# Cross-attention and mixture-of-experts block: ScalarE scales the context rows back, and the front stage is put in another order

## Chip, cores, metric

One core of one Trainium2 chip. The metric is the device time of one execution in microseconds (us), taken as the median of the runs.

## The reference, cut to what matters

x and the context are (4, 1024, 1024) in float32. Two quantised operands are multiplied, then a mixture of experts follows.

```
xq = quant_dequant per row and 128 columns of layernorm(x)      # scale = 448 / max|x|, rounded to fp8
wq = quant_dequant per 128x128 block of the context
x  = x + einsum('emk,enk->emn', xq, wq)
x  = x + moe(layernorm(x))   # router, 8 of 32 experts a token, and a shared expert, all in float32
```

The kernel computes both parts in float32: rounding to fp8 is done by adding and subtracting a power of two that depends on the value's exponent, and every large product is made of three fp32r products of a high and a low part.

## The kernel before, in words

The work falls into two stages. The **front stage** normalises, quantises and multiplies: 32 row tiles of 128 rows (four batches of 8), and 32 context tiles of 128 context rows, whose columns must be transposed to be the moving operand. The **expert stage** then runs some 330 tiles of 128 tokens through gate, up and down products.

The front stage is software-pipelined by hand. A loop over steps s (from -2 to 43) is unrolled on every engine, and each engine has its own fixed list of pieces for a step: `step_act` (L674) on ScalarE, `step_dve` (L926) on VectorE, the loops at L443 for GpSimd, L1305 for TensorE and L329 for the SP queue. Each list names a piece and the tile that it takes, as a lag behind s: `context_max(s)`, `context_scales(s - 1)`, `attend(s - 10, 0)`. Nothing is reordered at run time: an engine waits where its list waits. In this text "step s" is an engine's pass through its list for that s.

A context tile c goes through these pieces. VectorE takes the largest absolute values of its 8 column blocks (`context_max`, L831). TensorE, VectorE and TensorE again spread the largest over the rows (`context_max`, `context_max_all`: a reduction L838 and a copy L840). `context_scales` (L842) makes the reciprocal (`cinv`) and the scale back (`cscale`). ScalarE multiplies the tile by `cinv` in 8 instructions (`context_quotient`, L622). VectorE builds the rounding constant in two passes (`context_step`, L805 and L853). GpSimd adds and subtracts it (`context_sum` L406, `context_round` L410, which writes bf16). TensorE transposes the rounded tile in bf16 (`context_turn`, L1258), ScalarE copies it out of PSUM (`context_out`, L617), GpSimd multiplies it by `cscale` into SBUF (`context_dequant`, L415), ScalarE makes the high part (`early_hi`, `late_hi`) and VectorE the low part (`early_lo` L817, `late_lo` L825), both from SBUF. The first four tiles of a batch are split tile by tile, in part, and the rest of the batch in eight wide pieces.

A row tile t goes through: `row_moments` (VectorE), `centred` (ScalarE), `row_max` and `row_scales` (VectorE), `scaled` (GpSimd), `row_step` (VectorE), `row_sum` and `row_round` (GpSimd), `back` (ScalarE, 8 instructions), `rows_turn` (TensorE), `rows_hi` (ScalarE), `rows_lo` (VectorE), `attend` (TensorE, two halves of 24 products), `residual` (VectorE), `x1_moments`, `variances`, `root`, `inverse_roots` (VectorE, with the root on ScalarE), `norm` (ScalarE), `norm_turn`, `norm_out` and `logits`. `inverse_roots` (L876) serves `row_scales` and `norm`.

The SP queue carries the loads and stores of this stage, in the order of its own loop: `norm_store` writes the normalised rows to `tokens`, `ctx_load`, `x1_store`, `res_load` and `x_load` follow. At steps 35 and 36 it starts the loads of the first two sets of expert weights (`shared_set`, 2 MB each, L342 and L345). `norm(t)` on ScalarE waits until `norm_store(t - 1)` has landed (L654).

## Time and profile before

| what | value |
|---|---|
| median of three runs | 6451.64 us (6447.31 to 6451.77) |
| the profiled execution's own time | 6447.19 us |
| its span | 6445.6 us |
| TensorE busy | 6182.8 us, 96% |
| VectorE busy | 2524.1 us, 39% |
| ScalarE busy | 1948.7 us, 30% |
| GpSimd busy | 3046.2 us, 47% |
| mean granted TensorE clock | 0.984 of full speed |

How to read it: busy time is a mean over two stages with different limits, so the share of the whole says little about the front stage. A line number in a row is that of the listing above. In a row of the timeline the columns are start, length, engine, line, operation, output and inputs, how many instructions are merged (x8), and in brackets the idle time before it and what ended it. The granted clock of TensorE is 1.00 at 2.4 GHz and 0.50 at 1.2 GHz.

### The profile page before, as it was taken

The numbers are of one execution on the slowest core, as the hardware profiler recorded it, in microseconds if no ns is written. First come the engines' busy times: TensorE is split into PE (matmuls) and PEld (weight loads), VectorE is DVE, ScalarE is ACT, GpSimd is POOL, SyncE is SP. The second block draws the span as 40 slices with busy tenths as digits, with TensorE's granted clock in tenths as the row PEclk, the third lists the DMA queues.
The fourth block names the chain that finished last, engine by engine and source line by source line (L and its number), as shares of the span: only waits on it lengthen the run. The fifth ranks groups of instructions, "written<-read, shape, count | busy, mean of one in ns | idle before, by whom it ended". The sixth has DMA issues, their size and how long they took to land.

```text
span 6445.6 us, 95507 instructions
## 1 busy us (share of the span) xinstructions
PE 6182.8 (96%) x28267; PEld 5116.3 (79%) x28269; DVE 2524.1 (39%) x3529; ACT 1948.7 (30%) x3291; POOL 3046.2 (47%) x2793
## 2 busy tenths in 40 slices
PE   2778999999999999999999999999999999999998
PEld 2667777888878888888888888888888888888887
DVE  8999645332222323333333233333333333343231
ACT  4555411222222222233222232222232323243221
POOL 6666100455325454444544545454454544455444
PEclk9888999999999999999999999999999999999999
DMA  2333522243344555556555465555575756576333
GB/s 82 120 125 121 168 63 59 62 104 62 65 96 78 95 98 99 104 114 128 105 99 103 75 129 105 98 105 101 102 143 99 144 100 142 104 145 137 61 64 59
DMA packets 304546, 654.98 MB, mean 102 GB/s; under 512 B 86302, under 2 KB 119072, under 8 KB 304480
## 3 DMA queue, kind: packets, MB, share of 16 engines
q0 software_dynamic: 155296, 322.67, 29.8%
q1 hardware_dynamic: 149184, 331.53, 19.8%
q8 instruction: 30, 0.49, 0.0%
q14 instruction: 36, 0.29, 0.0%
HBM read 441.39 MB, written 210.34 MB: 101 GB/s over the span
## 4 chain that ended last, share of the span: by engine, by line
PE 89%; DVE 6%; issue 2%; DMA 2%; POOL 0%; ACT 0%; DVEq 0%; SPq 0%; POOLq 0%; ACTq 0%
PE bank L1238 29%; PE bank L1240 29%; PE bank L1239 29%; PE bank L1380 2%; DVE w_lo L821 1%; DMA idx_g<-slots 1%; DVE w_raw L807 1%; PE bank L1233 1%; DVE sm L880 0%; DMA scr<-tokens 0%; DVE qscale L897 0%; POOL scr L476 0%; DVE xT_lo L911 0%; DVE amax L889 0%; DVE w_lo L911 0%
## 5 line engine op out<-in xcount | busy, mean ns | idle before, releaser
L1238 PE MATMUL bank<-w_hi,xT_hi 128*128 128x512 f32 x5600 | 2230.8, 398 | 45.9 <-DVE w_lo L829 26.2
L1240 PE MATMUL bank<-w_hi,xT_lo 128*128 128x512 f32 x5600 | 2194.8, 392 | 0.0
L1239 PE MATMUL bank<-w_lo,xT_hi 128*128 128x512 f32 x5600 | 2191.9, 391 | 0.0
L476 POOL DMA_INDIRECT scr<-tokens,idx_q x1088 | 1077.4, 990 | 482.1 <-issue 240.1
L1238 PEld LDWEIGHTS bank<-w_hi,xT_hi 128*128 128x128 f32 x5600 | 1060.7, 189 | 261.4 <-issue 47.1
L1240 PEld LDWEIGHTS bank<-w_hi,xT_lo 128*128 128x128 f32 x5600 | 1058.7, 189 | 228.3
L1239 PEld LDWEIGHTS bank<-w_lo,xT_hi 128*128 128x128 f32 x5600 | 1061.7, 190 | 211.6
L500 POOL DMA_INDIRECT out_dram<-row_out,idx_s x270 | 466.1, 1726 | 1532.8 <-ACT row_out L732 1522.5
L1238 PE MATMUL bank<-w_hi,hT 128*128 128x512 f32 x2928 | 1149.3, 393 | 10.1 <-issue 10.0
L1239 PE MATMUL bank<-w_lo,hT 128*128 128x512 f32 x2928 | 1145.1, 391 | 0.0
L1003 DVE TENSOR_TENSOR hidden<-bank,hidden 128x512 f32<-128x512 f32 x334 | 230.6, 691 | 2139.5 <-PE bank L1240 2134.6
L1240 PE MATMUL bank<-w_hi,hT 128*128 128x512 f32 x2672 | 1041.4, 390 | 0.0
L672 ACT ACTIVATE xT_hi<-scr 128x512 fp32r<-128x512 f32 x670 | 386.8, 624 | 1549.3 <-PE bank L1240 1484.5
L1013 DVE TENSOR_TENSOR hT<-bank,hT 128x512 fp32r<-128x512 f32 x334 | 230.5, 690 | 1201.9 <-ACT hT L774 1201.9
L1238 PEld LDWEIGHTS bank<-w_hi,hT 128*128 128x128 f32 x2928 | 554.5, 189 | 127.1 <-issue 10.9
L757 ACT ACTIVATE hidden<-bank 128x512 f32<-128x512 f32 x334 | 199.7, 598 | 1484.6 <-PE bank L1240 1484.6
L1239 PEld LDWEIGHTS bank<-w_lo,hT 128*128 128x128 f32 x2928 | 554.1, 189 | 114.8
L732 ACT ACTIVATE row_out<-bank,idx_s 128x512 f32<-128x512 f32 x540 | 367.6, 686 | 848.3 <-PE bank L1240 848.3
L815 DVE TENSOR_TENSOR w_lo<-w_raw,w_hi 128x1024 fp32r<-128x1024 f32 x408 | 472.4, 1220 | 332.5 <-ACT w_hi L600 330.0
L1240 PEld LDWEIGHTS bank<-w_hi,hT 128*128 128x128 f32 x2672 | 502.1, 188 | 104.3
L977 DVE STREAM_TRANSPOSE scr<-scr 128x1024 f32<-128x1024 f32 x335 | 415.3, 1240 | 104.7 <-DMA scr<-tokens 46.9
L468 POOL DMA_DIRECT2D idx_g<-slots x273 | 450.4, 1650 | 0.4
(197 smaller groups left out, 4250.1 us busy)
## 6 DMA issues: line engine op xcount, KB each, us to landing
w_raw<-in_L_ffn_w_gate_dram SPq DMA_DIRECT2D x128, 512.0 KB, 8.7
w_raw<-in_L_ffn_w_up_dram SPq DMA_DIRECT2D x128, 512.0 KB, 16.8
w_raw<-in_L_ffn_w_down_dram SPq DMA_DIRECT2D x32, 2048.0 KB, 8.0
scr<-tokens SPq DMA_DIRECT2D x64, 512.0 KB
out_dram<-row_out POOLq DMA_DIRECT2D x64, 512.0 KB, 14.1
scr<-tokens,idx_q POOLq DMA_INDIRECT x1088, 2.9
w_raw<-in_ctx_dram SPq DMA_DIRECT2D x32, 512.0 KB, 4.1
scr<-in_x_dram SPq DMA_DIRECT2D x32, 512.0 KB, 5.7
```

Of the source, the lines that this page charges most:

```text
L468: pool.dma_start(idx_g[n][:], of.unsqueeze(0).to_broadcast([QB, P])).then_inc(s_idx_g[n], 16)
L476: pool.indirect_dma_start(out=row_in[:, r * QH:(r + 1) * QH], out_offset=None, in_=token_quarters, in_offset=bass.IndirectOffsetOnAxis(ap= ...
L500: pool.indirect_dma_start(out=out[:, :], out_offset=bass.IndirectOffsetOnAxis(ap=idx_s[m][:, 0:1].bitcast(U32), axis=0), in_=row_out_t[m], ...
L672: act.activation(xT_hi[:, 4 * c:4 * c + 4, :], v3(row_tr[:, c * 512:(c + 1) * 512], 4, P), ACT.Copy).then_inc(s_xhi, 1)
L732: act.activation(row_out_t[m][:, c * 512:(c + 1) * 512], bank[6 + c][:], ACT.Copy, scale=idx_s[m][:, 1:2].bitcast(F32)).then_inc(s_y, 1)
L815: v.tensor_tensor(w_lo[:, c, part], w_raw[:, c, part], w_hi[:, c, part].bitcast(F32), ALU.subtract).then_inc(s_wlo[c], 1)
L977: v.transpose(row_tr.rearrange("p (k r j) -> p r k j", k=KB, r=QB), row_in.rearrange("p (r k i) -> p r k i", r=QB, k=KB)).then_inc(s_tr, 1)
L1003: v.tensor_tensor(hid, bank[1][:], silu, ALU.mult).then_inc(s_h, 1)
L1013: v.tensor_tensor(hT_lo, v3(bank[5][:], 4, P), hT_hi.bitcast(F32), ALU.subtract).then_inc(s_hlo, 1)
L1238: pe.matmul(dst, xs[0], ws[0], start=first, stop=False)
L1239: pe.matmul(dst, xs[0], ws[1], start=False, stop=False)
L1240: return pe.matmul(dst, xs[1], ws[0], start=False, stop=last)
```

## The change

The context's rounded tile stays in float32. ScalarE multiplies it by `cscale` in place, in 8 instructions (`context_back`), ahead of the transpose. TensorE transposes it in float32 into two PSUM banks (3 and 5, four blocks each), ScalarE writes the high part straight from PSUM (`context_hi`) and VectorE the low part with PSUM as one of its inputs (`context_lo`), two instructions a tile each. `context_out`, `context_dequant`, `early_hi`, `late_hi`, `early_lo`, `late_lo` and `variances` are gone. `context_turn` now takes tile s - 5 (or, for the last four tiles of a batch, one tile in step 8b + 9 and three in step 8b + 10).

Nine buffers hold context tiles where there were three. The small vectors of `context_scales`, `row_max`, `row_scales` and `inverse_roots` lie in PSUM bank 1. `rows_turn`, `rows_hi`, `rows_lo`, `norm_turn` and `norm_out` work in one bank each, half by half. `res_load` is two loads of half the size. Both weight sets start at step 35. The order of the pieces is new on every engine; on VectorE `context_max_all` stands right behind `row_step`. In the expert stage the product of gate and up is written over `silu`, the next `silu` waits for the transpose of the last, and the first up product waits for the last `inverse_roots`. The diff, cut:

```diff
-cdeq = raw_rows[:, 0:4, :]
-cin = [raw_rows[:, 4 + n, :] for n in range(3)]
-cstep = raw_rows[:, 7, :]
+cin = [raw_rows[:, n, :] for n in range(8)] + [scr[:, 5, :]]
...
+cstep = scr[:, 6, :]
+res = [silu[:], sel_e[:].bitcast(F32)]
+small = bank[1]
+max_b, max_c, inv_c = small[:, P:P + KB], small[:, P + KB:P + 2 * KB], small[:, P + 2 * KB:P + 3 * KB]
+amax, qmax, qinv = (small[:, P + n * KB:P + (n + 1) * KB] for n in (3, 4, 5))
+root_p, newton = (small[:, P + 6 * KB + 2 * n:P + 6 * KB + 2 * n + 2] for n in range(2))
...
+def half_batch(w, b, h):
...
+    return w[:, (2 * b + h + 1) % 3, :].rearrange("p (k i n) -> p k i n", k=KB, i=4)
...
-        after(sp, s_cround, c - 2)
-        sp.dma_start(cin[c % 3], ctx_rows[c * P:(c + 1) * P, :]).then_inc(s_cin[c % 3], 16)
+        after(sp, s_cT, 2 * (c - 8))
+        sp.dma_start(cin[c % 9], ctx_rows[c * P:(c + 1) * P, :]).then_inc(s_cin[c % 9], 16)
...
-        sp.dma_start(res[:], x_rows[t * P:(t + 1) * P, :]).then_inc(s_res, 16)
+        for h in range(2):
+            sp.dma_start(res[h], x_rows[t * P:(t + 1) * P, h * 512:(h + 1) * 512]).then_inc(s_res, 16)
...
-        if live(s + 2):
-            ctx_load(s + 2)
+        if live(s + 1):
+            ctx_load(s + 1)
...
         if s == TT + 3:
-            sp.wait_ge(s_blo, 5 * B)
+            sp.wait_ge(s_cT, 2 * TT)
             shared_set(0, 0, shared_w[0])
-        if s == TT + 4:
-            sp.wait_ge(s_cround, TT)
             shared_set(0, 1, shared_w[1])
...
     def context_round(c):
         pool.wait_ge(s_csum, c + 1)
-        after(pool, s_cT, c)
-        pool.tensor_tensor(cq[:], cin[c % 3], cstep, ALU.subtract).then_inc(s_cround, 1)
-    def context_dequant(c):
-        b, i = divmod(c, BT)
...
-        if i < 4:
-            after(pool, s_blo, 5 * b)
...
-        else:
-            pool.wait_ge(s_alo, 4 * b + 4)
-            pool.tensor_tensor(cdeq.rearrange("p j (k i n) -> p (j k) i n", k=2, i=4)[:, :, i - 4], q,
-                               scale.to_broadcast([P, KB, P]), ALU.mult).then_inc(s_cdeq, 1)
+        pool.tensor_tensor(cin[c % 9], cin[c % 9], cstep, ALU.subtract).then_inc(s_cround, 1)
...
     for s in range(FIRST, LAST):
-        if live(s - 3):
-            context_dequant(s - 3)
         if live(s - 7):
             scaled(s - 7)
+        if live(s - 7):
+            row_sum(s - 7)
         if live(s - 1):
             context_sum(s - 1)
         if live(s - 7):
-            row_sum(s - 7)
+            row_round(s - 7)
         if live(s - 1):
             context_round(s - 1)
-        if live(s - 7):
-            row_round(s - 7)
...
-    def early_hi(c):
-        b, i = divmod(c, BT)
...
-        for u in range(EARLY):
...
-            ins = act.activation(unit(hi_rows, b, u)[:, :, i], v3(cdeq[:, i, 2 * u * P:2 * (u + 1) * P], 2, P), ACT.Copy)
...
-    def context_out(c):
-        act.wait_ge(s_cT, c + 1)
-        after(act, s_cdeq, c - 1)
-        act.activation(cqT[c % 2], bank[5][:].bitcast(BF16), ACT.Copy).then_inc(s_cqT, 1)
+    def context_back(c):
+        act.wait_ge(s_cround, c + 1)
+        for k in range(KB):
+            part = cin[c % 9][:, k * P:(k + 1) * P]
+            ins = act.activation(part, part, ACT.Copy, scale=cscale[:, c % BT, k:k + 1])
+        ins.then_inc(s_cdeq, 1)
+    def context_hi(c):
+        b, h, i = c // BT, c % BT // 4, c % 4
+        for m in range(2):
+            act.wait_ge(s_cT, 2 * c + m + 1)
+            if m == 0 and 2 * b + h >= 3:
+                act.wait_ge(s_prod, 16 * b - 1 if h else 16 * (b - 1))
+            act.activation(half_batch(w_hi, b, h)[:, 4 * m:4 * m + 4, i], v3(bank[(3, 5)[m]][:], 4, P), ACT.Copy).then_inc(s_chi, 1)
...
     def root(n):
-        act.wait_ge(s_var, n)
-        act.activation(sd[:], sm[:, 0, :], ACT.Sqrt).then_inc(s_root, 1)
+        act.wait_ge(s_mean, min(n, TT))
+        after(act, s_mean_x1, n - LN_LAG)
+        act.activation(sd[:], mv[:, :, 1], ACT.Sqrt, bias=eps[:, 0:1]).then_inc(s_root, 1)
...
     def step_act(s):
         if live(s - 3):
-            context_out(s - 3)
+            context_back(s - 3)
         if live(s - 9):
-            rows_hi(s - 9)
+            rows_hi(s - 9, 0)
+        if live(s - 11) or live(s - 6):
+            root(s - 5)
+        if live(s - 12):
+            norm_out(s - 12, 0)
+        if live(s - 1):
+            context_quotient(s - 1)
+        if live(s - 5) and (s - 5) % BT < 4:
+            context_hi(s - 5)
+        if batch(s - 9) is not None:
+            for i in range(4, 5):
+                context_hi(s - 9 + i)
+        if batch(s - 10) is not None:
+            for i in range(5, 8):
+                context_hi(s - 10 + i)
+        if live(s - 12):
+            norm_out(s - 12, 1)
+        if live(s - 9):
+            rows_hi(s - 9, 1)
+        if live(s - 8):
+            back(s - 8)
         if live(s - 13):
             logits_out(s - 13)
-        if live(s - 1):
-            context_quotient(s - 1)
-        if batch(s - 9) is not None:
-            late_hi(batch(s - 9), (3,))
-        if live(s - 12):
-            norm_out(s - 12)
+        if live(s - 11):
+            norm(s - 11)
         if live(s - 6):
             centred(s - 6)
-        if live(s - 11) or live(s - 6):
-            root(s - 5)
-        if batch(s - 10) is not None:
-            late_hi(batch(s - 10), (4, 5, 6, 7))
-        if live(s - 8):
-            back(s - 8)
-        if live(s - 3) and (s - 3) % BT < 4:
-            early_hi(s - 3)
-        if live(s - 11):
-            norm(s - 11)
...
-    def early_lo(c):
...
-            ins = v.tensor_tensor(unit(lo_rows, b, u)[:, :, i], v3(cdeq[:, i, 2 * u * P:2 * (u + 1) * P], 2, P),
-                                  unit(hi_rows, b, u)[:, :, i].bitcast(F32), ALU.subtract)
-        ins.then_inc(s_alo, 1)
-    def late_lo(b, us):
...
-            v.tensor_tensor(flat(lo_rows, u), cdeq_3 if u == EARLY else cdeq[:, u - 4, :], flat(hi_rows, u).bitcast(F32), ALU.subtract).then_inc(s_blo, 1)
+    def context_lo(c):
+        b, h, i = c // BT, c % BT // 4, c % 4
+        for m in range(2):
+            v.wait_ge(s_chi, 2 * c + m + 1)
+            hi, lo = (half_batch(w, b, h)[:, 4 * m:4 * m + 4, i] for w in (w_hi, w_lo))
+            v.tensor_tensor(lo, v3(bank[(3, 5)[m]][:], 4, P), hi.bitcast(F32), ALU.subtract).then_inc(s_clo, 1)
...
     def context_scales(c):
...
-        link(v.tensor_scalar(cinv[:, 0, :], bank[3][:, 0:KB], W_EPS, None, ALU.max))
-        link(v.reciprocal(cinv[:, 1, :], cinv[:, 0, :]))
...
-        v.tensor_scalar(cscale[:, i * KB:(i + 1) * KB], cinv[:, 0, :], 1.0 / FP8_MAX, None, ALU.mult)
-        v.tensor_scalar(cinv[:, 1, :], cinv[:, 1, :], FP8_MAX, None, ALU.mult).then_inc(s_cinv, 1)
+        link(v.tensor_scalar(max_c, max_b, W_EPS, None, ALU.max))
+        link(v.reciprocal(inv_c, max_c))
+        after(v, s_cdeq, c - BT + 1)
+        v.tensor_scalar(cscale[:, c % BT, :], max_c, 1.0 / FP8_MAX, None, ALU.mult)
+        v.tensor_scalar(cinv[:], inv_c, FP8_MAX, None, ALU.mult).then_inc(s_cinv, 1)
...
+    def inverse_roots(n):
         v.wait_ge(s_mean, min(n, TT))
...
+        after(v, s_mean_x1, n - LN_LAG)
...
+        v.reciprocal(root[:], sd[:])
+        link(v.reciprocal(root_p, sd[:]))
+        link(v.tensor_tensor(newton, root_p, root[:], ALU.mult))
+        link(v.scalar_tensor_tensor(newton, mv[:, :, 1], LN_EPS, newton, ALU.add, ALU.mult))
+        link(v.tensor_scalar(newton, newton, -0.5, 1.5, ALU.mult, ALU.add))
+        v.tensor_tensor(sm[:, 0, :], newton, root[:], ALU.mult)
+        link(v.tensor_tensor(root_p, newton, root[:], ALU.mult))
+        v.scalar_tensor_tensor(sm[:, 1, :], mv[:, :, 0], -1.0, root_p, ALU.mult, ALU.mult).then_inc(s_inv, 1)
...
+        link(v.tensor_reduce(amax, v3(quot[t % 3], KB, P), AX_X, ALU.max, apply_absolute_value=True))
...
+        link(v.tensor_scalar(qmax, amax, sm[:, 0, 0:1], ACT_EPS, ALU.mult, ALU.max))
+        link(v.reciprocal(qinv, qmax))
+        v.tensor_scalar(qs[:, 1, :], qmax, 1.0 / FP8_MAX, None, ALU.mult)
+        v.tensor_scalar(qs[:, 0, :], qinv, sm[:, 0, 0:1], -FP8_MAX, ALU.mult, ALU.mult).then_inc(s_qs, 1)
...
     def step_dve(s):
-        if live(s - 1):
-            context_scales(s - 1)
-        if batch(s - 10) is not None:
-            late_lo(batch(s - 10), (3,))
-        if live(s - 11):
-            residual(s - 11)
-        if live(s - 7):
-            row_max(s - 7)
-        if live(s):
-            context_max(s)
-        if live(s - 7):
-            row_scales(s - 7)
         if live(s - 6):
             row_moments(s - 6)
         if live(s - 11):
+            residual(s - 11)
+        if live(s - 1):
+            context_scales(s - 1)
+        if live(s - 11):
             x1_moments(s - 11)
+        if live(s - 7):
+            row_max(s - 7)
+        if live(s - 9):
+            rows_lo(s - 9, 0)
+        if live(s - 7):
+            row_scales(s - 7)
         if live(s - 11) or live(s - 6):
-            variances(s - 5)
+            inverse_roots(s - 5)
+        if live(s):
+            context_max(s)
+        if batch(s - 9) is not None:
+            for i in range(4, 5):
+                context_lo(s - 9 + i)
+        if batch(s - 10) is not None:
+            for i in range(5, 8):
+                context_lo(s - 10 + i)
+        if live(s - 1):
+            context_step(s - 1)
+        if live(s - 7):
+            row_step(s - 7)
         if live(s):
             context_max_all(s)
-        if live(s - 1):
-            context_step(s - 1)
         if live(s - 9):
-            rows_lo(s - 9)
-        if batch(s - 10) is not None:
-            late_lo(batch(s - 10), (4, 5, 6, 7))
-        if live(s - 11) or live(s - 6):
-            inverse_roots(s - 5)
-        if live(s - 7):
-            row_step(s - 7)
-        if live(s - 3) and (s - 3) % BT < 4:
-            early_lo(s - 3)
-    v.wait_ge(s_const, 18)
+            rows_lo(s - 9, 1)
+        if live(s - 5) and (s - 5) % BT < 4:
+            context_lo(s - 5)
...
     def context_turn(c):
-        pe.wait_ge(s_cround, c + 1)
-        after(pe, s_cqT, c)
-        for k in range(KB):
-            last = pe.transpose(bank[5][:].bitcast(BF16)[:, k * P:(k + 1) * P], cq[:, k * P:(k + 1) * P], ident_b[:])
-        last.then_inc(s_cT, 1)
-    def rows_turn(t):
+        pe.wait_ge(s_cdeq, c + 1)
+        for m in range(2):
+            after(pe, s_clo, 2 * (c - 1) + m + 1)
+            transposes(bank[(3, 5)[m]], cin[c % 9], m, s_cT)
+    def rows_turn(t, h):
         pe.wait_ge(s_back, t + 1)
...
+        after(pe, s_qlo, 2 * t + h)
+        transposes(bank[0], quot[t % 3], h, s_qT)
...
         pe.wait_ge(s_qlo, 2 * t + 2)
+        pe.wait_ge(s_clo, 16 * b + 8 * h + 8)
         after(pe, s_x1, 2 * t + h - 1)
...
+            ws = [half_batch(w, b, h)[:, k].rearrange("p i n -> p (i n)") for w in (w_hi, w_lo)]
...
     for s in range(FIRST, TT + 11):
         if live(s - 13):
             logits(s - 13)
+        if live(s - 5) and (s - 5) % BT < 4:
+            context_turn(s - 5)
         if live(s - 12):
-            norm_turn(s - 12)
+            norm_turn(s - 12, 0)
         if live(s - 10):
             attend(s - 10, 0)
+        if batch(s - 9) is not None:
+            for i in range(4, 5):
+                context_turn(s - 9 + i)
+        if batch(s - 10) is not None:
+            for i in range(5, 8):
+                context_turn(s - 10 + i)
+        if live(s - 9):
+            rows_turn(s - 9, 1)
+        if live(s - 12):
+            norm_turn(s - 12, 1)
         if live(s):
             context_max(s)
         if live(s - 10):
             attend(s - 10, 1)
-        if live(s - 2):
-            context_turn(s - 2)
+        if live(s - 8):
+            rows_turn(s - 8, 0)
         if live(s):
             context_max_all(s)
-        if live(s - 8):
...
         pe.wait_ge(s_wlo[1], set_no * PARTS + PARTS)
+        if not at_once:
+            pe.wait_ge(s_inv, TT + LN_LAG)
```

## Rows read from the trace of the kernel before

**Rows 1.** Busy time by stretch; columns: stretch, PE, PEld, DVE, ACT, POOL, granted clock, DMA, GB/s

```profile
144.44:653.61 509.17, 408.92 (x2089) 341.62 (x2090) 465.00 (x820) 267.58 (x628) 313.82 (x151) 0.85 0.37 119
653.61:772.30 118.69, 112.29 (x606) 95.81 (x605) 63.98 (x147) 49.31 (x103) 31.44 (x14) 0.99 0.56 169
900.00:6445.00 5545.00, 5515.21 (x24905) 4561.07 (x24904) 1795.77 (x2255) 1543.26 (x2365) 2599.66 (x2555) 1.00 0.51 99
```

**Rows 2.** Groups of instructions by line, VectorE, 144.44 to 653.61; busy us, mean ns

```profile
L821 DVE TENSOR_TENSOR w_lo<-w_raw,w_hi 128x256 fp32r<-128x256 f32 x36 | 64.7, 1849 | 0.0
L850 DVE TENSOR_SCALAR cscale<-cinv 128x8 f32<-128x8 f32 x22 | 43.1, 1958 | 0.8
L808 DVE TENSOR_SCALAR w_raw<-w_raw 128x1024 f32<-128x1024 f32 x46 | 31.9, 694 | 1.6
...
L880 DVE TENSOR_TENSOR sm<-sm 128x2 f32<-128x2 f32 x24 | 24.4, 1017 | 0.8
```

**Rows 3.** Timeline of VectorE, one step of the front stage

```profile
387.23 1.27 DVE L921 TENSOR_TENSOR row_out<-bank,hidden 128x512 f32<-128x512 f32 x2
...
397.00 0.28 DVE L838 TENSOR_REDUCE amax_k<-bank 8x1 f32<-8x128 f32 x1 [2.50 <-PE bank L1248]
...
403.39 5.39 DVE L821 TENSOR_TENSOR w_lo<-w_raw,w_hi 128x256 fp32r<-128x256 f32 x3
408.71 0.15 DVE L846 TENSOR_SCALAR cinv<-bank 128x8 f32<-128x8 f32 x1
...
409.13 1.88 DVE L850 TENSOR_SCALAR cscale<-cinv 128x8 f32<-128x8 f32 x1
410.92 0.16 DVE L851 TENSOR_SCALAR cinv<-cinv 128x8 f32<-128x8 f32 x1
411.00 0.68 DVE L921 TENSOR_TENSOR row_out<-bank,hidden 128x512 f32<-128x512 f32 x1
```

**Rows 4.** Timeline of GpSimd in the same step

```profile
391.55 1.90 POOL L433 TENSOR_TENSOR w_raw<-w_raw,qscale 128x1024 f32<-128x1024 f32 x1 [2.34 <-DVE qscale L900]
...
403.56 2.46 POOL L437 TENSOR_TENSOR w_raw<-w_raw 128x1024 f32<-128x1024 f32 x1 [2.23 <-DVE w_raw L808]
...
408.46 2.52 POOL L441 TENSOR_TENSOR w_raw<-w_raw 128x1024 f32<-128x1024 f32 x1
410.94 1.89 POOL L427 TENSOR_TENSOR w_raw<-scr,cscale 128x1024 f32<-128x1024 bf16 x1
```

**Rows 5.** Timeline of all engines, 16.4 to 19 us

```profile
16.51 2.35 POOL L413 TENSOR_TENSOR sel_e<-w_raw 128x1024 bf16<-128x1024 f32 x1
...
18.43 0.51 DVE L840 COPY amax_b<-amax_k 8x128 f32<-8x128 f32 x1
```

**Rows 6.** One line, its instructions: ns min/median/max

```profile
L840 DVE COPY amax_b<-amax_k x32: 214/215/507, 8.7 to 595.4; 8x128 f32<-8x128 f32 x32
```

**Rows 7.** Timeline of TensorE: two steps without context work, and a start after a wait

```profile
411.23 1.94 PE L1233 MATMUL bank<-ident,scr 128*128 128x128 f32 x8 [5.43 <-DVE cinv L851]
...
655.71 1.03 PE L1233 MATMUL bank<-ident,w_raw 128*128 128x128 f32 x8
...
670.11 1.03 PE L1233 MATMUL bank<-ident,w_raw 128*128 128x128 f32 x8
```

**Rows 8.** Timeline of ScalarE in the step of rows 3

```profile
387.35 2.44 ACT L626 ACTIVATE w_raw<-w_raw,cinv 128x128 f32<-128x128 f32 x8 [5.09 <-DVE cinv L851]
...
404.22 1.07 ACT L650 ACTIVATE xT_hi<-bank 128x512 fp32r<-128x512 f32 x2
```

**Rows 9.** Busy time of one us of the stretch, columns as in rows 1

```profile
636.00:637.00 1.00, 1.00 (x6) 1.00 (x7) 1.00 (x2) 0.42 (x2) 1.00 (x1) 0.50 0.00 0
```

**Rows 10.** Timeline, the SP queue, ScalarE and TensorE where the first weights are loaded

```profile
673.91 0.59 SPq L327 DMA_DIRECT2D tokens<-scr  x1
...
688.52 1.24 ACT L656 ACTIVATE scr<-row_out,sm 128x1024 f32<-128x1024 f32 x1 [9.94 <-issue]
...
689.81 1.40 PE L1233 MATMUL bank<-ident,scr 128*128 128x128 f32 x8 [2.55 <-ACT scr L656]
```

More of the change, by code:

```diff
@@ L97, in xattn_moe_program @@
         mv = sb("mv", [P, 2, 2])
-        sm = sb("sm", [P, 6, 2])
+        sm = sb("sm", [P, 2, 2])
         sd = sb("sd", [P, 2])
-        amax = [sb(f"amax{n}", [P, KB]) for n in range(2)]
+        root = sb("root", [P, 2])
         amax_c = sb("amax_c", [P, KB])
@@ L721, in first_tile @@
                 split_hi(2, 0)
-                norm_out(TT - 1)
+                for h in range(2):
+                    norm_out(TT - 1, h)
                 logits_out(TT - 1)
@@ L1379, in tile @@
                 for m in range(IB):
-                    last = pe.transpose(bank[5][:, m * P:(m + 1) * P], hid[:, m * P:(m + 1) * P], ident[:])
+                    last = pe.transpose(bank[5][:, m * P:(m + 1) * P], silu[:, m * P:(m + 1) * P], ident[:])
                 last.then_inc(s_hT, 1)
```

210 lines of the change are left out of this document (63 added, 147 removed).

## The prediction

> **What bounds the kernel now.** I read the busy times by stretch first. From 900 us on, the expert stage keeps TensorE busy for 5515 of 5545 us at a granted clock of 1.00 [rows 1]. The change puts nothing on that path: the product written over `silu` is the same instruction, and the added wait (on the transpose of tile t - 1) is met before gate t begins, as that transpose stands ahead of it in TensorE's list. So the expert stage neither gains nor loses, and what follows is about the 509 us between the first `residual` (step 11) and the one of step 35, the fill before them and the drain behind.
>
> In those 509 us VectorE is busy for 465, TensorE for 409 at a mean clock of 0.85, GpSimd for 314, ScalarE for 268 [rows 1]. VectorE bounds the stage, and its groups by line show that much of this is no work: the early split L821 takes 64.7 us, L850, a product of eight columns, 43.1 us at 1958 ns each, and L880, on two columns, 24.4 us at 1017 ns [rows 2], where L851, of L850's shape, takes 0.16 us [rows 3]. The timelines say what holds them: the split runs from 403.39 to 408.7 while GpSimd's passes run from 403.56 on, and L850 ends at 411.01 when GpSimd's L441 has ended, at 410.98 [rows 3, 4]. The copy L840 shows the same in the fill: begun at 18.43, it ends at 18.94, just behind GpSimd's pass, which ends at 18.86; 0.51 us, where its median is 0.215 [rows 5, 6]. Instructions with an input in PSUM are not held: L846 takes 0.15 at 408.71 beside L441, and L921 0.68 at 411.00 beside L427 [rows 3, 4].
>
> **The change, part by part.** *VectorE.* A step with an early tile goes from 387.23 to 411.00, 23.77 us [rows 3]. Taken out: the split, 5.32 (403.39 to 408.71); what L850 lasts beyond 0.16, 1.72, as its input now lies in PSUM; the same for L880, 1.02 - 0.16 = 0.86 [rows 2, 3]; and the 2.50 of waiting at L838, since TensorE's small transpose now comes well ahead of it in the lists. That leaves 13.4. Added: a second reciprocal and a closed link behind `row_max`, some 0.3; `context_lo`, two instructions with one PSUM input, 1.27 as the two of L921 [rows 3]. And a new hold: `context_max_all` stands right behind `row_step`, whose end starts GpSimd's `row_sum`. The reduction L838 takes 0.28 [rows 3], so the copy comes some 0.2 us after a pass of 2.46 [rows 4] has begun. Held to its end, that costs 2.2. From below it is 0 (the copy slips in first), from above two passes, 4.9. I take 2.2, from the row that shows just this copy held to the end of one pass [rows 5]. Sum: **17.1 us** with one context tile, **15.8** without.
>
> The small vectors in PSUM I cost at nothing: a read there takes what one from SBUF does (L846 0.15, L851 0.16 [rows 3]). A small write to PSUM no row shows; the bounds are 0 and, from L838's 0.28 against 0.16, 0.12 for each of some ten, 1.2 us a step. I take 0, as the nearest shapes are equal, and keep 1.2 for a rival. The Trainium skill (Perfetto Trace Analysis, Optimizing Scalar/DVE Operations) speaks against this part: about 60 ns of data access for a VectorE instruction on SBUF and 125 on PSUM. By it, an estimate of 15 instructions x 65 ns is 1 us a step, 23 us over 24 steps, and the sum would end at 6373. For reads the trace does not agree.
>
> *TensorE.* Without context work a step takes 14.40 us at full clock (655.71 to 670.11); eight float32 transposes are at most 1.03, two small ones some 0.2 [rows 7]: **15.6**, 1.5 less than VectorE. *ScalarE*: three times eight instructions, 7.3, three pairs out of PSUM, 3.2 [rows 8], two whole-tile passes of hardly over 1.2 each and small ones: 13.5. *GpSimd* loses `context_dequant` and keeps 1.90 + 4 x 2.5 = 11.9 [rows 4]. Its four passes begin at `row_step`'s end, some 4.6 us before VectorE's step ends (reduction, held copy, `rows_lo`, `context_lo`), and so are over 5.3 us into the next, ahead of the 7 us at which `row_scales` releases `scaled` (the pieces before it are those of the 13.4). These three engines lie beside VectorE and cost nothing; were VectorE faster than 15.6, TensorE would be the end.
>
> *SP.* `ctx_load` goes one step later but has nine buffers; it and the split `res_load` are still issued a step ahead of use: nothing.
>
> *The clock.* Behind 5.43 us of waiting, eight transposes took 1.94 us [rows 7], against 1.03; at 636 us TensorE, busy all the time, was granted 0.50 [rows 9]. The new waits are about 1 us a step. I allow 0.2 us for it: 17.3 and 16.0.
>
> *The batch step.* In step 8b + 10 three tiles turn one behind the other through two banks: half a tile is 0.5 (TensorE), 0.6 (ScalarE [rows 8]) and 0.68 (VectorE), with hand-overs 1.9, before its bank is free. Three tiles take 5.4, and `attend`'s second half waits for them: 15.8 + 5.4 = 21.2, and 1.8 for a low clock behind it: 23.
>
> *Sum of steps 11 to 34.* 13 x 17.3 + 6 x 16.0 + 2 x 23 = 367; steps 32 and 33 have no new context tile, 15.5 each by TensorE; step 34 is a batch step without one, 20.5. Total 418 against 509.2 [rows 1]: **-91**.
>
> *Fill.* A context tile alone runs `context_scales` 0.6, `context_quotient` 2.44 [rows 8], `context_step` 1.4 (two passes as L808 [rows 2]), the reduction 0.28, the held copy 2.4, a transpose 0.3: 7.5 a step for steps 1 to 4, from 9.3 us. Steps 5 to 10 I put at 8.6 (`context_lo` joins), 9.8 (moments and roots), 13.1 (the row tile's scales and step), 14.2, 14.2 (GpSimd's passes now reach into `context_step`) and 20 (a batch step). The first `residual` comes at about 121; before it was 144.4: **-23**. Without the copy's hold it would be some 18 less.
>
> *Drain.* Eight steps of 14.4 are 115; before they took 118.7 [rows 1]. There `norm_store` was issued at 673.91 behind 2 MB of weights; ScalarE waited 9.94 us for it and TensorE 2.55 [rows 10]. Now 4 MB stand ahead of it. Another 2 MB at the 169 GB/s of this stretch [rows 1] is 12 us; an emptier queue makes it 6. I take 8 for TensorE's longer wait and 3 for the clock behind it: **+11**. The weights come no sooner to use. The first up product waits for the last `inverse_roots`: **+1**.
>
> Sum: -91 - 23 + 11 + 1 = -102 on the profiled execution's 6447.2, so 6345; the median of the runs lies 4.4 above that execution: **6350**.
>
> **The rivals.** *No hold (0.13).* The copy gets in ahead of GpSimd. VectorE falls to 14.9 and TensorE's 15.6 is the end: 1.5 less in 15 steps, 2.2 in eight of the fill, 40 in all: **6310**. For it: the two start within 0.3 us of each other. Against: where the rows show them meet, GpSimd was first.
>
> *Small writes to PSUM are slow (0.08).* 1.2 us in 24 steps, 29: **6379**. The skill's page above says the like. For it: no row shows such a write. Against: reads cost nothing.
>
> *More holds (0.15).* If `scaled` starts late, the two passes of `context_step` or `row_step`, which have both ends in SBUF as L850 has, run into GpSimd's. One more hold of 2.3 in each of 21 steps: 48, **6398**. For it: only some 2 us lie between GpSimd's last pass and `scaled`.
>
> *Slower: TensorE stays at 1.2 GHz (0.06).* The place is the wait before `context_max` and the one before `rows_turn`, in every step. If the clock never came back, 15.6 would be near 28: 10.7 us over 17.3 in 24 steps, +257: **6607**. The old time is passed when a step is 102 / 24 = 4.3 longer, 21.6, with about half of TensorE's work at the low clock. Against: before, with waits of up to 5.43, the mean was 0.85 [rows 1], 30% of the time at the low level.
>
> *The change does not do what it says (0.05).* ScalarE's new eight instructions stand at the head of its list; if they made `root` late, VectorE would wait in `inverse_roots` and the step stay near 21: no change, **6450**. Against: their 2.44 us fit ahead of the `x1_moments` for which `root` waits anyway.
>
> **How the numbers follow.** The forecast has 0.53. 0.2% is 13 us, about what a measurement of this kernel can tell from no change. Faster: 0.53 + 0.13 + 0.08 + 0.15 = 0.89; I take 0.88. Same 0.05, slower 0.07. The range takes in the first three rivals: 6305 to 6400.
>
> **What would show it.** A `residual` every 17.3 us between two batch steps, the first at 121; L840 near 2.4 us in most of its 32 instances; `context_lo` at 0.68 an instruction, never held; no instruction of eight columns above 0.3 us; a clock above 0.85 in the stage; TensorE waiting for `norm` for about 10 us once after the weights start. It would be wrong if the steps are 21 us or more, if the passes of `context_step` are held, or if the clock stays at half.

## The result and the profile after

The changed kernel takes 6336.1 us, the median of 4 runs (6334.2 to 6338.7), beside 6450.3 for the kernel before on the same chip: a ratio of 0.9824, 95% interval 0.9807 to 0.9841. The forecast was 6350 with a range of 6305 to 6400. The profiled execution took 6337.8 us, its span is 6336.3.

| stretch | before, us | after, us | difference | forecast |
|---|---|---|---|---|
| to the first `residual` | 144.4 | 123.2 | -21 | -23 |
| steps 11 to 34 | 509.2 | 405.2 | -104 | -91 |
| drain, to the second half of the last `residual` | 118.7 | 133.7 | +15 | +11 |
| from there to the end | 5673.3 | 5674.3 | +1 | +1 |

Line numbers from here on are those of the kernel that a row comes from; in the changed kernel `residual` is L872, the copy of `context_max_all` L798 and `context_lo` L787. Busy time by stretch, the columns as in [rows 1]:

```profile
123.16:528.31 405.15, 387.73 (x2116) 322.59 (x2116) 374.37 (x845) 295.11 (x788) 267.41 (x119) 0.99 0.45 150
528.31:662.04 133.73, 108.16 (x569) 91.31 (x567) 62.42 (x151) 48.12 (x100) 26.91 (x13) 0.90 0.50 150
900.00:6336.00 5436.00, 5405.22 (x24404) 4470.09 (x24403) 1748.20 (x2091) 1520.16 (x2324) 2600.37 (x2548) 1.00 0.52 100
```

In the front stage TensorE's busy time has nearly closed up to the stretch (388 of 405 us), and its granted clock is 0.99 where it was 0.85; its longest wait there is 1.3 us. In the drain TensorE is busy for 108 of 134 us, where it was busy for 112 of 119. The costliest groups of VectorE in the front stage, as in [rows 2]:

```profile
L798 DVE COPY amax_b<-amax_k 8x128 f32<-8x128 f32 x21 | 49.3, 2347 | 0.7
L787 DVE TENSOR_TENSOR w_lo<-bank,w_hi 128x512 fp32r<-128x512 f32 x48 | 30.7, 677 | 13.5 <-ACT w_hi L576 13.5
L843 DVE TENSOR_REDUCE bank<-w_raw 128x8 f32<-128x1024 f32 x24 | 28.2, 1174 | 0.0
```

The 64.7 us of the early split and the 43.1 and 24.4 of the two small products [rows 2] are gone. At the head stands the copy of 1024 numbers, at 2347 ns each, where the forecast put its new hold. The timeline of one step, VectorE first, then GpSimd, as in [rows 3, 4]:

```profile
203.86 0.69 DVE L872 TENSOR_TENSOR row_out<-bank,silu 128x512 f32<-128x512 f32 x1
...
214.65 0.27 DVE L796 TENSOR_REDUCE amax_k<-bank 8x1 f32<-8x128 f32 x1
214.96 2.35 DVE L798 COPY amax_b<-amax_k 8x128 f32<-8x128 f32 x1
217.24 0.67 DVE L862 TENSOR_TENSOR xT_lo<-bank,hT 128x512 fp32r<-128x512 f32 x1
...
220.51 0.69 DVE L872 TENSOR_TENSOR row_out<-bank,silu 128x512 f32<-128x512 f32 x1
```

```profile
214.82 2.42 POOL L400 TENSOR_TENSOR w_raw<-w_raw 128x1024 f32<-128x1024 f32 x1 [3.11 <-DVE w_raw L773]
217.16 2.40 POOL L387 TENSOR_TENSOR w_raw<-w_raw,scr 128x1024 f32<-128x1024 f32 x1
219.51 2.36 POOL L404 TENSOR_TENSOR w_raw<-w_raw 128x1024 f32<-128x1024 f32 x1
221.84 2.40 POOL L391 TENSOR_TENSOR w_raw<-w_raw,scr 128x1024 f32<-128x1024 f32 x1
```

The copy begins 0.14 us behind GpSimd's pass (214.82) and ends with it, at 217.3. `rows_lo`, which reads PSUM, runs beside the next pass in its usual 0.67. VectorE has no gap: the step is 16.65 us (203.86 to 220.51), the sum of VectorE's own list.

### The profile page after: what moved, and what is told of

The parts are those of the page before. It is cut to its first block, busy times and chain, and to the rows that moved or that the text cites. A ratio compares the mean times of both kernels' runs of the same rounds, so it can differ in the third digit from the quotient of the medians.

```text
span 6336.3 us, 95699 instructions
## 1 busy us (share of the span) xinstructions
PE 6167.7 (97%) x28267; PEld 5099.6 (80%) x28269; DVE 2399.5 (38%) x3562; ACT 1988.2 (31%) x3511; POOL 2982.4 (47%) x2744
## 4 chain that ended last, share of the span: by engine, by line
PE 89%; DVE 5%; issue 3%; DMA 2%; ACT 1%; POOL 0%; SPq 0%; DVEq 0%; POOLq 0%; ACTq 0%
PE bank L1188 29%; PE bank L1190 29%; PE bank L1189 29%; PE bank L1327 2%; DVE amax_b L798 1%; DMA idx_g<-slots 1%; DVE w_lo L787 0%; DVE bank L843 0%; PE bank L1183 0%; DVE row_out L872 0%; DVE scr L772 0%; DMA scr<-tokens 0%; DMA tokens<-scr 0%; POOL scr L437 0%; DVE w_raw L772 0%
## 5 line engine op out<-in xcount | busy, mean ns | idle before, releaser
L1190 PE MATMUL bank<-w_hi,xT_lo 128*128 128x512 f32 x5856 | 2290.4, 391 | 0.0
L1190 PEld LDWEIGHTS bank<-w_hi,xT_lo 128*128 128x128 f32 x5856 | 1103.6, 188 | 237.4
L955 DVE TENSOR_TENSOR silu<-bank,silu 128x512 f32<-128x512 f32 x334 | 230.5, 690 | 2167.7 <-PE bank L1190 2159.0
L722 ACT ACTIVATE silu<-bank 128x512 f32<-128x512 f32 x334 | 199.7, 598 | 1489.3 <-PE bank L1190 1489.3
## 6 DMA issues: line engine op xcount, KB each, us to landing
w_raw<-in_L_ffn_w_up_dram SPq DMA_DIRECT2D x128, 512.0 KB, 16.5
```

The lines of the kernel that those rows point to most:

```text
L955: v.tensor_tensor(silu[:], bank[1][:], silu[:], ALU.mult).then_inc(s_h, 1)
L1190: return pe.matmul(dst, xs[1], ws[0], start=False, stop=last)
```

## The experiments

Each run is beside runs of the kernel before on its own chip, whose medians lie between 6446.0 and 6450.3; differences of a few us between medians of two sets are therefore judged by their steps in the trace.

**What sets the step, and what holds the copy.** Two ways to free the copy: it reads PSUM (`amax_p` is a free column of `small`), or it stands where GpSimd runs no pass.

```diff
-link(v.tensor_reduce(amax_k[:], small[0:KB, 0:P], AX_X, ALU.max))
+link(v.tensor_reduce(amax_p, small[0:KB, 0:P], AX_X, ALU.max))
...
-v.tensor_copy(amax_b[:], amax_k[:].to_broadcast([KB, P])).then_inc(s_cred, 1)
+v.tensor_copy(amax_b[:], amax_p.to_broadcast([KB, P])).then_inc(s_cred, 1)
```

> The reduction in front of the copy writes its eight maxima to PSUM, so that the copy of 8x128 reads PSUM and not SBUF; order and counts stay. Theory (the copy is held by GpSimd's pass, VectorE sets the step, TensorE is next at 15.6 us): the copy falls from 2.35 to about 0.2 us, a step with one context tile from 16.65 to about 15.7, one without from 15.45 to 14.7, together -17 in steps 11 to 34; the fill loses another 15 to 21; about 6301 us (6290 to 6315). Rival (TensorE, busy 107.4 of 114 us in 123 to 237, already sets the step): the copy falls but the steps stay above 16.3 and only the fill gains: 6318. Second rival (the copy is slow for its place behind the reduction, whatever it reads): copy stays at 2.3, time 6336.

```diff
+    if live(s) and s < 7:
+        context_max_all(s)
     if live(s - 1):
         context_step(s - 1)
+    if live(s) and s >= 7:
+        context_max_all(s)
     if live(s - 7):
         row_step(s - 7)
-    if live(s):
-        context_max_all(s)
```

> Only the place of context_max_all in VectorE's list is moved: between context_step and row_step, and in the steps before 7 ahead of context_step; operands stay in SBUF. GpSimd starts no pass between the two rounding steps in a steady step, since row_sum, which waits for row_step, stands ahead of context_sum. Theory (the hold is a matter of meeting GpSimd's pass): the copy takes about 0.2 us in most of its 32 instances, and the time is that of the copy out of PSUM, about 6300 us (6285 to 6315). Rival (position does not matter): copy 2.3, 6336.

Measured: 6311.5 us (ratio 0.9784, 0.9767 to 0.9800) out of PSUM, 6310.4 (0.9787, 0.9770 to 0.9803) in the new place. The copy's line in the first trace and in the second (count, then least, median and most ns):

```profile
L799 DVE COPY amax_b<-bank x32: 278/279/280, 8.7 to 442.1; 8x128 f32<-8x128 f32 x32
```

```profile
L798 DVE COPY amax_b<-amax_k x32: 214/215/2412, 9.0 to 442.3; 8x128 f32<-8x128 f32 x32
```

The busy time from 398 to 474 us, in which no batch step falls, in the first, in the second and in the changed kernel, columns as in [rows 1]:

```profile
398.00:474.00 76.00, 76.00 (x439) 65.41 (x438) 64.78 (x166) 58.23 (x157) 54.28 (x25) 1.00 0.46 153
```

```profile
398.00:474.00 76.00, 76.00 (x439) 65.43 (x438) 64.48 (x166) 58.22 (x155) 55.66 (x25) 1.00 0.46 153
```

```profile
398.00:474.00 76.00, 75.32 (x413) 62.87 (x413) 73.47 (x169) 57.16 (x157) 53.06 (x24) 1.00 0.50 167
```

So the copy costs 0.28 us when it reads PSUM and 0.215 when it reads SBUF and meets no pass, and both edits give the same 25 us. The step goes from 16.65 to 15.78 in both; it does not fall by the 2.1 us that the copy loses. TensorE is now busy for 76.00 of 76 us, and VectorE, at 64 to 65, waits. TensorE's share alone would not tell, since it was 75.32 in the changed kernel; VectorE's waits do. In this stretch of the changed kernel it had none, and in the first run it now waits 1.2 us or more in each of the five steps, for ScalarE, while TensorE waits for nothing:

```profile
430.77 0.21 DVE L820 BATCH_NORM_AGGREGATE mv<-stats 128x2 f32<-128x12 f32 x1 [1.21 <-ACT w_raw L590]
```

That settles which engine is next and at what price. Steps 11 to 34 lost 17.9 and 18.9 us (expected 17). The fill lost 11.5 and 10.9, not the 15 to 21 expected. The first run's timeline shows two reasons. In three of the early steps VectorE now waits 2.25 us for GpSimd where it waited 1.39 for ScalarE. And two passes of `context_step` now meet GpSimd's `scaled` and take 2.30 and 1.99, where they took 1.76 and 0.68. The first of them, with GpSimd's pass:

```profile
71.28 2.30 DVE L773 TENSOR_SCALAR scr<-w_raw 128x1024 uint32<-128x1024 uint32 x1 [1.39 <-POOL w_raw L392]
```

```profile
71.12 1.91 POOL L397 TENSOR_TENSOR w_raw<-w_raw,qscale 128x1024 f32<-128x1024 f32 x1
```

An instruction that is long by itself thus ends behind the pass that holds it, here by 0.55 us (73.58 against 73.03). What these two reasons leave of the difference was not followed.

With the copy out of PSUM the drain of the profiled execution was 4.5 longer; that execution was the slowest of its four (6301.8 to 6313.8). TensorE's one long wait in the drain, the subject of the runs on the drain below, took 16.80 there in place of 13.65, which is 3.1 of the 4.5. With the loads behind the store, under "Both gains together", the drain up to `residual`(31) is 116.7 with either place of the copy, so the excess went with that wait.

**What a hold is.** First two vectors of the changed kernel back to SBUF, in tiles of their own:

```diff
+root_s = sb("root_s", [P, 2])
+max_s = sb("max_s", [P, KB])
...
-root_p, newton = (small[:, P + 6 * KB + 2 * n:P + 6 * KB + 2 * n + 2] for n in range(2))
+root_p = root_s[:]
+max_c = max_s[:]
+_, newton = (small[:, P + 6 * KB + 2 * n:P + 6 * KB + 2 * n + 2] for n in range(2))
```

> Two small vectors, the clamped maximum and the first inverse root, go back from PSUM to SBUF, so that cscale<-max and the product of the two roots have both ends in SBUF again; the rest stays. Theory (such an instruction is held by GpSimd's pass): the product of roots begins 0.2 us after GpSimd's scaled and takes 1.7 us in place of 0.17, cscale 0.8 to 2 in place of 0.17; a step goes from 16.65 to about 19, the time up by 35 to 60 us to about 6386. Rival (VectorE has room, since TensorE sets the step): under +10 us.

Measured: 6409.4 us (0.9943, 0.9926 to 0.9959), 73 above the changed kernel; the step is 20.2. Timeline of VectorE, then of GpSimd:

```profile
211.09 0.16 DVE L807 TENSOR_SCALAR max_s<-bank 128x8 f32<-128x8 f32 x1
211.28 0.21 DVE L808 RECIPROCAL bank<-max_s 128x8 f32<-128x8 f32 x1
211.52 2.12 DVE L810 TENSOR_SCALAR cscale<-max_s 128x8 f32<-128x8 f32 x1
...
217.86 1.83 DVE L838 TENSOR_TENSOR bank<-root_s,root 128x2 f32<-128x2 f32 x1
```

```profile
211.24 2.37 POOL L395 TENSOR_TENSOR w_raw<-w_raw,scr 128x1024 f32<-128x1024 f32 x1
217.77 1.90 POOL L400 TENSOR_TENSOR w_raw<-w_raw,qscale 128x1024 f32<-128x1024 f32 x1 [4.16 <-DVE qscale L856]
```

Both products end with the pass that they meet. Together they add 3.6 us to the step, more than the 2.4 expected, because `cscale` met nearly a whole pass. That is the price of these two vectors in the changed kernel, all else left as it is: with them back in SBUF two thirds of the 114 us are gone.

Then the reverse, in the kernel before: the clamped maximum alone in PSUM, and next its reciprocal too (`max_p` is a column group of bank 3; the diff is that of the first run, and the second has a group `inv_p` in place of `cinv[:, 1, :]` wherever it is read or written but for the last output).

```diff
-link(v.tensor_scalar(cinv[:, 0, :], bank[3][:, 0:KB], W_EPS, None, ALU.max))
-link(v.reciprocal(cinv[:, 1, :], cinv[:, 0, :]))
+link(v.tensor_scalar(max_p, bank[3][:, 0:KB], W_EPS, None, ALU.max))
+link(v.reciprocal(cinv[:, 1, :], max_p))
...
-v.tensor_scalar(cscale[:, i * KB:(i + 1) * KB], cinv[:, 0, :], 1.0 / FP8_MAX, None, ALU.mult)
+v.tensor_scalar(cscale[:, i * KB:(i + 1) * KB], max_p, 1.0 / FP8_MAX, None, ALU.mult)
 v.tensor_scalar(cinv[:, 1, :], cinv[:, 1, :], FP8_MAX, None, ALU.mult).then_inc(s_cinv, 1)
```

> The kernel before with one thing of the change alone: the clamped maximum of context_scales lies in PSUM, so that cscale<-max, 1958 ns and 43.1 us in all, reads PSUM. Theory (such an instruction is held by GpSimd and VectorE sets the step): it falls to 0.16 to 0.22 us, the time by 30 to 43 us to about 6412. Rival (the time turns into a longer wait in front of the reduction of the maxima, 2.50 us in the row shown, or a longer split): under 12 us gained, 6436 or more.

> The kernel before with the clamped maximum and its reciprocal both in PSUM, so that neither cscale<-max nor cinv<-inverse, the two small products of context_scales, has both ends in SBUF. With the maximum alone nothing was gained: the hold went on to the next such instruction (1858 ns in place of 160). Theory (a hold lasts to the end of GpSimd's pass and falls on the first instruction with both ends in SBUF that meets it; what follows now, residual out of PSUM and two reductions, isn't held): both at about 0.2 us, 30 to 43 us gained, about 6410. Rival (VectorE is not what sets the step before): 6440 or more.

Measured: 6446.1 us against 6446.0 (0.9999, 0.9989 to 1.0009) with the maximum alone, 6414.4 against 6448.3 (0.9947, 0.9930 to 0.9963) with both. Timeline of the first run:

```profile
407.26 0.17 DVE L851 TENSOR_SCALAR cscale<-bank 128x8 f32<-128x8 f32 x1
407.34 1.78 DVE L852 TENSOR_SCALAR cinv<-cinv 128x8 f32<-128x8 f32 x1
```

Groups of the second run, 144 to 620 us:

```profile
L900 DVE TENSOR_SCALAR qscale<-qscale 128x8 f32<-128x8 f32 x24 | 22.7, 947 | 0.8
L901 DVE TENSOR_SCALAR qscale<-qscale,sm 128x8 f32<-128x8 f32 x24 | 17.5, 729 | 0.0
...
L851 DVE TENSOR_SCALAR cscale<-bank 128x8 f32<-128x8 f32 x21 | 3.5, 166 | 0.7
L852 DVE TENSOR_SCALAR cinv<-bank 128x8 f32<-128x8 f32 x21 | 3.2, 154 | 0.0
```

With the maximum alone, the instruction that took 1958 ns takes 0.17 us, and the next one, which took 0.16 [rows 3], takes 1.78: the hold went to its neighbour, which no expectation had, and nothing was gained. With both free, 34 us came back, and the products of `row_scales` took over a part, 18 us (L900, which is L899 in the kernel before, went from 618 to 947 ns, and L901 from 315 to 729). In these rows a hold is not a cost of the instruction on which the profile shows it; it goes with GpSimd's pass, and when one instruction no longer pays it, the next one with both ends in SBUF does.

**ScalarE against GpSimd for the scaling back.** The part of the change that names it, undone by itself: one pass of GpSimd at the end of its list of the step.

```diff
-act.wait_ge(s_cround, c + 1)
-for k in range(KB):
-    part = cin[c % 9][:, k * P:(k + 1) * P]
-    ins = act.activation(part, part, ACT.Copy, scale=cscale[:, c % BT, k:k + 1])
-ins.then_inc(s_cdeq, 1)
+q = v3(cin[c % 9], KB, P)
+pool.wait_ge(s_cround, c + 1)
+pool.tensor_tensor(q, q, cscale[:, c % BT, :].unsqueeze(2).to_broadcast([P, KB, P]), ALU.mult).then_inc(s_cdeq, 1)
...
+if live(s - 2):
+    context_back(s - 2)
...
-if live(s - 3):
-    context_back(s - 3)
```

> The scaling back of a context tile goes from ScalarE (eight instructions, 2.44 us) to GpSimd (one pass, about 1.9 us, at the end of its list of the step); order of VectorE and TensorE stay. By my sums GpSimd then works 13.8 of 16.65 us: its passes end 3.7 us into VectorE's step, the new one at 5.6, and scaled is released at 5.8. Theory (the gain is VectorE's time, and ScalarE was as good as GpSimd so long as scaled is not late): no step longer by over 0.3 us, 6336 us (6328 to 6346). Rival (GpSimd has no room: scaled starts late and the passes of context_step are held behind it): 1 to 2.3 us a step in 21 steps, 6357 to 6385.

Measured: 6342.2 us (0.9837, 0.9821 to 0.9853), 6 above the changed kernel. GpSimd's timeline:

```profile
210.41 2.42 POOL L391 TENSOR_TENSOR w_raw<-w_raw,scr 128x1024 f32<-128x1024 f32 x1
212.77 1.91 POOL L396 TENSOR_TENSOR w_raw<-w_raw,cscale 128x1024 f32<-128x1024 f32 x1
215.03 1.90 POOL L401 TENSOR_TENSOR w_raw<-w_raw,qscale 128x1024 f32<-128x1024 f32 x1 [0.35 <-DVE qscale L850]
```

The pass ends 0.35 us before `scaled` is released, and a step with a context tile keeps its 16.65. Steps without one are 0.4 longer (15.84), batch steps 1.6 shorter (21.28), the fill 4 longer. The choice between the two engines is thus worth about 0.1%; the gain lies elsewhere. For the two vectors that is shown above. How much of it the split that is gone, the new order and the nine buffers bring was not tried one by one.

**The drain.** Where do its 15 us come from? In the changed kernel's timelines (SP's queue, ScalarE, TensorE), against [rows 10]:

```profile
548.08 2.75 SPq L261 DMA_DIRECT2D w_raw<-in_L_ffn_sw_up_dram  x4
550.87 3.85 SPq L310 DMA_DIRECT2D tokens<-scr  x1
...
571.36 1.24 ACT L614 ACTIVATE scr<-row_out,sm 128x1024 f32<-128x1024 f32 x1 [16.45 <-issue]
...
572.65 1.12 PE L1183 MATMUL bank<-ident,scr 128*128 128x128 f32 x4 [13.65 <-ACT scr L614]
```

`norm` waits for the store of the tile before, which was issued behind 4 MB of weights. First the up weights a step later, as before the change; then the gate weights behind that store and the up weights two steps later.

```diff
 if s == TT + 3:
     sp.wait_ge(s_cT, 2 * TT)
     shared_set(0, 0, shared_w[0])
+if s == TT + 4:
     shared_set(0, 1, shared_w[1])
```

> The load of the up weights goes back to the step behind that of the gate weights, so 2 MB and not 4 MB stand ahead of norm_store of tile 24. Theory (the drain is 15 us longer than before for that load): ScalarE's wait in norm falls from 16.45 to about 10 us, TensorE's from 13.65 to 3 to 6, the time from residual(24) to residual(31) from 133.7 to about 121; 6324 us (6320 to 6329). Rival (the drain is longer because of the new static order): the wait shifts to a later norm_store and the drain keeps 130 or more; 6333 to 6337.

```diff
 if live(s - 12):
     norm_store(s - 12)
+if s == TT + 4:
+    sp.wait_ge(s_cT, 2 * TT)
+    shared_set(0, 0, shared_w[0])
+if s == TT + 6:
+    shared_set(0, 1, shared_w[1])
...
-if s == TT + 3:
-    sp.wait_ge(s_cT, 2 * TT)
-    shared_set(0, 0, shared_w[0])
-    shared_set(0, 1, shared_w[1])
```

> The gate weights are issued behind norm_store of tile 24 and not ahead of it, the up weights behind norm_store of tile 26, two steps later. The run with the up load alone moved gained 5 of the 15 us. Theory (the rest of the drain's excess is norm's wait for a store that stands behind the gate weights, reached early in TensorE's list, where norm_turn's first half now stands ahead of attend): the store is issued by 546 us, ScalarE's wait of 16.45 falls under 2, TensorE's 13.65 under 1, residual(24) to residual(31) from 133 to 120 to 123, 6321 us (6316 to 6326). Rival (stores and weights share the engines and the wait only moves to a later tile): 128 or more, 6330.

Measured: 6330.9 us (0.9817, 0.9801 to 0.9833) and 6324.0 (0.9808, 0.9792 to 0.9825). ScalarE's norm in the first run and in the second:

```profile
565.21 1.24 ACT L615 ACTIVATE scr<-row_out,sm 128x1024 f32<-128x1024 f32 x1 [9.66 <-issue]
585.35 1.24 ACT L615 ACTIVATE scr<-row_out,sm 128x1024 f32<-128x1024 f32 x1 [4.57 <-issue]
```

```profile
554.35 1.24 ACT L615 ACTIVATE scr<-row_out,sm 128x1024 f32<-128x1024 f32 x1
568.78 1.23 ACT L615 ACTIVATE scr<-row_out,sm 128x1024 f32<-128x1024 f32 x1
590.93 1.24 ACT L615 ACTIVATE scr<-row_out,sm 128x1024 f32<-128x1024 f32 x1 [6.81 <-issue]
```

With only the up weights moved, the wait falls to 9.66 and a second one of 4.57 comes up behind it: 3 us less in the drain, not 12, so in the drain that expectation fell to its rival, and the time lies between the two. With the store ahead of both, the first waits are gone and the drain from `residual`(24) to `residual`(31) takes 120.4 in place of 133.1. So moving both loads takes away 13 of the 15 us. But the place that they had before the change gives back only 3 of them. The other ten are there only with the new order as well, since the kernel before had its loads in that place and not this drain; which part of the order does it was not shown.

A third idea was that TensorE's list reaches `norm` too early now:

```diff
-if live(s - 12):
+if live(s - 12) and s < TT + 3:
     norm_turn(s - 12, 0)
 if live(s - 10):
     attend(s - 10, 0)
+if live(s - 12) and s >= TT + 3:
+    norm_turn(s - 12, 0)
```

> In the drain alone (from step 35 on) norm_turn's first half goes behind attend's first half in TensorE's list, as both halves stood behind a product before; the loads stay. Theory (the same late store costs TensorE more now since the list reaches norm earlier): half a product, 5.5 us, is done in the wait, TensorE's 13.65 falls to about 8, the drain from 133 to about 128, 6331 us (6328 to 6334). Rival (what comes behind, rows_turn and products, is pushed by as much): 6335 or more.

Measured: 6337.3 us (0.9829, 0.9813 to 0.9846), nothing gained. TensorE stood still at another place, and VectorE's timeline says why:

```profile
579.25 0.76 PE L1188 MATMUL bank<-w_hi,hT 128*128 128x512 f32 x1 [18.75 <-DVE row_out L872]
```

```profile
577.86 0.21 DVE L819 BATCH_NORM_AGGREGATE mv<-stats 128x2 f32<-128x12 f32 x1 [21.21 <-ACT w_raw L589]
```

ScalarE's `centred` stands right behind the late `norm`; the aggregation of `row_moments` waits for it, `residual` stands behind that, and `attend` waits for `residual`. So the last run also put `centred` ahead of `norm` from step 35 on.

> As the run with norm_turn behind attend, and on ScalarE, from step 35 on, centred ahead of norm. In that run TensorE waited 18.75 us for residual in place of 13.65 for norm: residual stood behind row_moments, whose aggregation waited 21.21 for centred, which stood behind the late norm on ScalarE. Theory (the late store reaches TensorE by two ways, norm_turn and, by centred, row_moments and residual, its products): with both ways open the aggregation does not wait for centred, half a product (5.5 us) or more is done in the wait, TensorE's longest wait falls under 10 and the drain from 133 to 125 to 129; 6330 us (6326 to 6333). Rival (a third way holds it): longest wait 13 or more, 6335 or more.

Measured: 6336.1 us (0.9828, 0.9812 to 0.9845). In the profiled execution the longest wait of TensorE is now the one below, and the drain is 127.7, as the theory had it; but that execution was the quickest of its four (6332.1 to 6337.4), and the median gained nothing. The second way is seen in the traces; that opening it is worth time is not shown.

```profile
574.12 1.11 PE L1185 MATMUL bank<-ident,scr 128*128 128x128 f32 x4 [8.02 <-ACT scr L614]
```

**Both gains together.** The copy in its new place, or out of PSUM in its old one, with the gate weights behind `norm_store` of tile 24 and the up weights behind that of tile 27.

> The changed kernel with the copy moved ahead of row_step, the gate weights behind norm_store of tile 24 and the up weights behind norm_store of tile 27, a step later than in the run before, where the load of rows and the up weights came together and ScalarE's norm waited 6.81 us. Theory (the two gains lie in different stretches and add): -11 in the fill, -19 in steps 11 to 34, -14 to -18 in the drain from 6336: 6290 us (6284 to 6296), a step with a context tile 15.78 with TensorE without a gap. Rival (the drain gives part back): 6297 to 6306.

> The changed kernel with the copy read out of PSUM in its old place and the same two moves of the weights. Theory: the same gains, since TensorE sets the step in both: within 4 us of the run with the copy moved, 6290 us (6284 to 6296). Rival (the rows of the run with the copy out of PSUM, whose drain was 4 us longer than that of the changed kernel, come back): 6296 to 6304.

Measured: 6291.9 us (0.9755, 0.9739 to 0.9772) and 6290.1 (0.9754, 0.9738 to 0.9771). The two gains lie in different stretches and add up: in the first of them the fill is 11.5 shorter than in the changed kernel, steps 11 to 34 18.9, the drain 16.5, and the sum, 46.8, is what the spans differ by, within 2.1. The medians fell by 44, more than the 26 and 12 of the two parts; the up weights also went one step later here than in the run with the loads alone, and what that step is worth by itself was not tried. Both beat the changed kernel by 0.7%.

## Why the prediction was right, step by step

- **VectorE bounds the stage, and holds by GpSimd are its waste**: right. The rivals of slower writes to PSUM and of more holds fell: apart from the copy and the reductions of whole tiles, no instruction of two or eight columns in the step is longer than 0.23 us, and the rounding passes take 0.69. Two passes of `context_step` outside the steady steps were held (1.76 us at 79.11, 1.40 at 484.95), and more of them are once the copy is free, so that rival names something that happens; it cost little here.
- **The new hold of the copy, 2.2 us**: it took 2347 ns where it had 215, so 2.13. The term rested on one row of the fill [rows 5], in which the copy was held for only 0.3 us, and on the place of the copy in the new list. The rival without the hold was priced at 6310; the two runs that take the hold away gave 6311.5 and 6310.4. That its number was met is luck in part. TensorE was next, as it said (forecast 15.6, measured 15.78). But it took 40 us off a forecast that was 14 too high, and the copy gave 25: 18 to 19 in steps 11 to 34 against its 22.5, and 11 in the fill against its 18.
- **The step, 17.3 and 16.0**: too long by 0.65 and 0.55, the largest miss, 13 us over 24 steps. In the step with a context tile the terms that missed were these. The clock was granted at 0.99, so its 0.2 was not needed. Two things that went were not taken off in full, 0.17 each: `variances` (L874) is gone and the sum left it in, and L880 was held for 1.03 in the step of [rows 3], where the sum took off the mean, 0.86. The second reciprocal and the link took 0.22 and not 0.3: 0.15 in the roots, which take 1.21 from L832 to the next instruction and took 2.09 before, 1.06 without the hold; and 0.07 behind `row_max`. The copy and `context_lo` were 0.06 and 0.07 too big, since merged lengths in the timeline overlap with what follows. Two lines of the timeline of [rows 3]:

  ```profile
  394.32 0.17 DVE L874 TENSOR_SCALAR sm<-mv 128x2 f32<-128x2 f32 x1
  ...
  400.16 1.19 DVE L880 TENSOR_TENSOR sm<-sm 128x2 f32<-128x2 f32 x1
  ```

- **Small vectors in PSUM at nothing**: right for time on VectorE. The estimate worked out from the Trainium skill (Perfetto Trace Analysis, Optimizing Scalar/DVE Operations) had 1 us a step more and 6373; the steps came out shorter than the sum without it. PSUM was a little slower in two places: the reciprocals of eight columns took 216 ns against 203 from SBUF to SBUF, and the copy itself 279 against 215.
- **The 1.72 of L850 and 0.86 of L880**: right as a sum, but for the 0.17 above, and wrong as a reason. The text took them off one by one, as if an instruction with its input in PSUM gave its time back. The kernel before with one such vector moved gained nothing. In the changed kernel's step all of them have moved, and the passes find only the copy to hold. The Trainium skill (SBUF — State Buffer, SBUF: two separate sides) states an exclusive lock on the pair of ports that VectorE and GpSimd share, taken for a whole instruction by the one that starts first. The rows agree: with the two vectors back in SBUF, L810 ends at 213.64 where the pass ends at 213.61, and L838 at 219.69 where it ends at 219.67.
- **ScalarE, GpSimd and SP at nothing**: right in the steps. GpSimd's passes end 5.2 us into VectorE's list of the step (at 224.24, the list from 219.04, where `row_moments` begins; forecast 5.3), and even a fifth pass fits.
- **Batch step 23, steps 32 to 34 at 15.5, 15.5 and 20.5**: 22.85, 13.95, 15.32 and 21.09.
- **Fill -23**: -21.
- **Drain +11**: +15. The step that failed is the cover: the text kept TensorE's old slack and added 8 to its wait of 2.55, so 10.6. It waited 13.65. From the end of one `norm` to the point where TensorE needs the next were 21.3 us before (665.97 to 687.26); now there are 17.4 (541.58 to 559.00). So the cover lost 3.9, while the store itself came 7.2 later and not 8: 2.55 + 3.9 + 7.2 is the 13.65. That wait is 3.1 of the 4 that the drain missed by; the rest was not followed. Which piece of the new order takes the 3.9 was not settled either, since the two runs on the order moved no median.
- **The clock staying low**: the rival did not come, with 0.99 granted in the steps. Its 28 us for a step at the low clock has no working: by the 1.94 against 1.03 us of [rows 7], 15.6 would be 29.

The misses add up to -13 in the steps, +2 in the fill and +4 in the drain, -7: the forecast for the profiled execution was 6345.2, and it took 6337.8. The other 6 us between 6350 and 6336 are no mechanism: before, the median of the runs lay 4.4 above the profiled execution, after it lies 1.7 below.

## What to carry to other kernels

When one engine's pass holds another's instructions, do not add up the long instructions and take them off one by one: ask which instruction will meet the pass once this one no longer does, and free all of them in the stretch, or move the cheap one to where the other engine is idle. Before pricing a freed engine, look for the next bound; a copy that lost 2.1 us gave 0.87 a step because TensorE stood right behind. Where a store that a chain needs shares a queue with bulk loads, issue the store first; here that alone was worth 12 us of the median.
